# Decoder kernel on one core: the first stage's weight preparation put in another order

## Chip, cores and metric

The kernel runs on one core of a Trainium2 chip. The metric is the device time of one execution in microseconds. Before the change it is 1322.36 us, the median of three runs (1322.25 to 1322.38).

## What is computed

One pre-norm decoder layer over x of 4 x 1024 x 512 in f32: a gated convolution block, a cross-attention block and a top-1 expert block, each added to x. Only the first block matters here. Cut to it, the reference is:

```python
p = hidden_states @ in_proj_w.T             # hidden_states = layernorm(x)
h, gate = (p[..., :I], p[..., I:])          # I = 1024
conv = conv_general_dilated(h, conv_w, ...) # 4 taps, 8 groups
h = (conv + conv_b) * silu(gate)
residual = h
hn = _layernorm(h, ln_g, ln_b)
m = silu(hn @ fc_w.T + fc_b) @ cproj_w.T + cproj_b
return (m + residual) @ out_w.T
```

The weights are prepared once, ahead of the first tile: fc_w is scaled by ln_g, the bias of fc becomes fc_b + fc_w ln_b, and cproj is multiplied into out (w2 = out_w cproj_w).

## The kernel before

All engines have programs of their own that meet at semaphores. The order within an engine is the order in which the code is written, and a transfer is asked for by the engine in whose program it stands (nearly all by SP). The kernel has a first stage (functions `prep_sp`, `prep_pool`, `prep_pe`, `prep_act`, `prep_dve`, lines 315 to 510), then eight tiles of 512 rows of x (`a_sp`, `a_pe`, ...), then the attention and expert stages. Nothing of the tiles can start on TensorE before the first stage has finished all its weights: `prep_pe` ends with waits for all pieces (`p_whi` and `p_wlo` at PIECES).

The first stage splits every f32 weight into two f16 parts. ScalarE writes the high part (line 428), VectorE the low part as weight minus high part (line 469). The pieces, in the order of both engines: eight of fc, two of out, four of cproj, two of conv, one of conv_d (the difference of two convolution taps, made ahead by GpSimd at line 373), four of in. The f16 parts of cproj are written over the f32 values of out, so ScalarE's first cproj piece waits until VectorE has done both out pieces.

TensorE has seven jobs there, one PSUM bank each: FC_B (line 388, fc_w ln_b in f32 as 32 products of a 128 x 128 weight block with one column), FC_G (line 398, 64 products with a column of ones), OUT_B (24 matmuls of 512 columns) and four W2 jobs (96 matmuls of 512 columns). OUT_B needs the low parts of out.

Beside this the first tile of x is normalised in four sub-blocks s = 0 to 3: ScalarE writes the normalised rows `xn` and their f16 high part (lines 191, 194), GpSimd the low part (line 198), and SP asks for two transposing transfers for each s into `xT` (line 178). The buffer for `xn` holds two sub-blocks, so ScalarE's s = 2 waits until the transposes of s = 0 have landed, and s = 3 for those of s = 1. GpSimd's subtraction for conv_d writes over the same buffer (`raw_conv_d` lies in `xn`), so it waits for all eight transposes (`xt_all`).

SP's order before is x, fc (2 transfers of 1 MB), out (2), the first half of cproj, the transposes of s = 0 and 1, the second half of cproj, the transposes of s = 2 and 3, conv (2), in (2 into the fc buffer, after FC_B is done), in (2 into the cproj buffer), small late vectors.

Of the kernel before, what the change touches and what calls it, by code (L numbers as in the profile page):

```python
# [13 lines left out]
P = 128  # L14
# [61 lines left out]
def bass_decoder_kernel(  # L76
# [9 lines left out]
    with top:  # L86
# [150 lines left out]
        ones16 = pb("ones16", [P, 1], F16)  # L237
        raw_conv_d = xn[:, :, :].rearrange("p s d -> p (s d)")
# [32 lines left out]
        FC_B_JOB, FC_G_JOB, OUT_B_JOB, W2_JOB = range(4)  # L271
# [12 lines left out]
        CONV_D_PIECE = CONV_PIECE + CONV_N  # L284
        IN_PIECE = CONV_D_PIECE + 1
        PIECES = IN_PIECE + IN_N

        def piece(n):

            if n < OUT_PIECE:  # L290
                k = n
                return fc_w[:, 0, k, :], fc_w[:, 1, k, :], raw_fc[k], g256[:, k:k + 1]
            if n < CPROJ_PIECE:
                q = n - OUT_PIECE
                hi, lo = [out_w[:, t, 4 * q:4 * q + 4, :].rearrange("p k n -> p (k n)") for t in range(2)]
# [5 lines left out]
            if n < CONV_D_PIECE:  # L301
# [6 lines left out]
            k = n - IN_PIECE  # L308
            return in_w[:, 0, k, :], in_w[:, 1, k, :], raw_in[k], W_SCALE
# [6 lines left out]
        def prep_sp(sp):  # L316
# [9 lines left out]
            for h in range(2):  # L326
                sp.dma_start(raw_cproj[:, half[h], :], cproj_raw[:, half[h], :]).then_inc(landed[f"cproj{h}"], 16)
                for s in (2 * h, 2 * h + 1):
                    transpose_x(sp, 0, s)
            for q in range(CONV_N):  # L330
                sp.dma_start(raw_conv[q], conv_raw[:, q, :]).then_inc(landed[f"conv{q}"], 16)
            sp.wait_ge(p_whi, FC_N)
            sp.wait_ge(p_wlo, FC_N)
            sp.wait_ge(p_job, FC_B_JOB + 1)
            for k in range(2):
                sp.dma_start(raw_in[k], in_wT[k * P:(k + 1) * P, :]).then_inc(landed[f"in{k}"], 16)
            sp.wait_ge(p_whi, CONV_PIECE)
# [10 lines left out]

            sp.wait_ge(p_whi, IN_PIECE)
            sp.wait_ge(p_wlo, IN_PIECE)  # L350
# [25 lines left out]
        def prep_pe(pe):  # L376
# [9 lines left out]
            for c in range(KD):  # L386
                for k in range(KI):
                    mm = pe.matmul(o[:, c:c + 1], raw_fc[k][:, c * P:(c + 1) * P], ln_bv[:, k:k + 1],
                                   start=(k == 0), stop=(k == KI - 1))
# [5 lines left out]
            for c in range(KD):  # L395
                for k in range(KI):
                    for q in range(2):
                        mm = pe.matmul(o[:, c:c + 1], fc_w[:, q, k, c * P:(c + 1) * P], ones16[:, :],
                                       start=(k + q == 0), stop=(k == KI - 1 and q == 1))
            mm.then_inc(p_job, 1)  # L400
# [19 lines left out]
        def prep_act(act):  # L420
# [25 lines left out]
            normalise_x(act, 0, 0, 2)  # L446
            normalise_x(act, 0, 0, 3)
            act.wait_ge(p_wlo, CPROJ_PIECE)
            for n in range(CPROJ_N):
                act.wait_ge(landed[f"cproj{n // 2}"], 16)  # L450
                split(CPROJ_PIECE + n)
            for q in range(CONV_N):
                act.wait_ge(landed[f"conv{q}"], 16)
                split(CONV_PIECE + q)
            act.wait_ge(p_dif, CONV_N)
            split(CONV_D_PIECE)
            for k in range(IN_N):
                act.wait_ge(landed[f"in{k}"], 16)
                split(IN_PIECE + k)
                if k < 2:  # L460
                    w2_hi(k)
            w2_hi(2)
            w2_hi(3)

        def prep_dve(dve):
# [22 lines left out]
            dve.scalar_tensor_tensor(cb16[:, 1, :], cproj_bv, W_SCALE, cb16[:, 0, :], ALU.mult, ALU.subtract)\
               .then_inc(p_vec, 1)
            for n in range(OUT_N):  # L490
                split(OUT_PIECE + n)
            dve.wait_ge(p_job, FC_G_JOB + 1)
            dve.tensor_scalar(fc_g[:, :], job_bank(FC_G_JOB)[:, 0:KD], H_SCALE, None, ALU.mult).then_inc(p_evac, 1)
            for n in range(CPROJ_N):
                split(CPROJ_PIECE + n)
            dve.wait_ge(p_job, OUT_B_JOB + 1)
            dve.tensor_scalar(out_b_row[:, :], job_bank(OUT_B_JOB)[:, :], 1.0 / W_SCALE ** 2, None,
                              ALU.mult).then_inc(p_evac, 1)
            for n in range(CONV_N):
                split(CONV_PIECE + n)  # L500
            split(CONV_D_PIECE)
            for k in range(IN_N):
                split(IN_PIECE + k)
                if k < 2:
                    w2_lo(k)
            w2_lo(2)
            w2_lo(3)
# [1072 lines left out]
```

## Time and profile before

| | |
|---|---|
| median of the runs | 1322.36 us |
| the profiled execution | 1322.27 us |
| its span | 1320.1 us (2.2 us lie around it) |
| TensorE busy | 1281.2 us, 97% |
| VectorE, ScalarE, GpSimd busy | 61%, 43%, 40% |
| first stage, to the first matmul of tile 0 | 60.3 us |

The profile lists a page with busy shares, a timeline of the instructions in order of time, the waits, and the transfers. In the timeline an entry gives its start, its duration, its engine, line, operation, output and inputs, and in brackets how long the engine had been idle and what ended that. Entries that follow one another without a pause are put together (x2, x8).

### The profile page before, as it was taken

How to read it: one execution, taken by the hardware profiler on the slowest of the kernel's cores; microseconds unless marked ns; L12 is line 12 of the kernel's file. 1: busy time of each engine (PE TensorE's matmuls, PEld its weight loads, DVE VectorE, ACT ScalarE, POOL GpSimd, SP SyncE). 2: the span in 40 equal slices, each digit the busy share in tenths (PEclk: the TensorE clock that was granted, in tenths of full speed). 3: DMA queues.
4: the chain of work that ended last, by engine and by line, in shares of the span. 5: the costliest groups of instructions: out<-in, count | busy, mean ns of one | idle time of the engine just before them, and what ended most of it. 6: DMA issues, size and time to landing. Idle time of an engine off the chain costs nothing. (4 is left out here: it accounts for less than half of the span.)

```text
span 1320.1 us, 20511 instructions
## 1 busy us (share of the span) xinstructions
PE 1281.2 (97%) x7124; PEld 675.6 (51%) x7124; DVE 810.5 (61%) x1979; ACT 571.2 (43%) x1408; POOL 521.8 (40%) x529
## 2 busy tenths in 40 slices
PE   4999999999999999999999999999996999999997
PEld 4455455445545544554554554455453555555553
DVE  4866348527536743743763475285675888888876
ACT  4644224314323432431442343144395666666653
POOL 2324303503421430341233035034205777777764
PEclk9999999999999999999999999999998999999999
DMA  8800110110011011011001101102210111112111
GB/s 245 300 34 1 33 65 1 32 65 1 5 28 64 2 32 66 1 22 43 32 1 32 65 1 33 64 1 73 56 65 9 41 57 55 59 49 65 49 41 40
DMA packets 62743, 63.65 MB, mean 48 GB/s; under 512 B 42544, under 2 KB 43312, under 8 KB 60592
## 3 DMA queue, kind: packets, MB, share of 16 engines
q1 hardware_dynamic: 61776, 62.24, 15.3%
q8 instruction: 59, 0.97, 0.3%
q14 instruction: 44, 0.36, 0.1%
q10 hardware_dynamic: 864, 0.08, 0.0%
HBM read 36.09 MB, written 16.78 MB: 40 GB/s over the span
## 5 line engine op out<-in xcount | busy, mean ns | idle before, releaser
L70 PE MATMUL bank<-xT,in_w 128*128 128x512 f16 x512 | 194.0, 379 | 0.2 <-issue 0.2
L72 PE MATMUL bank<-xT,in_w 128*128 128x512 f16 x512 | 194.0, 379 | 0.0
L71 PE MATMUL bank<-xT,in_w 128*128 128x512 f16 x512 | 194.0, 379 | 0.0
L1058 POOL TENSOR_TENSOR hsum<-hh 128x512 f32<-128x512 f32 x8 | 10.2, 1272 | 315.4 <-DVE hh L929 315.4
L1058 POOL TENSOR_TENSOR hsum<-hsum,hh 128x512 f32<-128x512 f32 x48 | 61.1, 1273 | 174.5 <-DVE hh L929 174.5
L801 ACT ACTIVATE work<-bank 128x512 f16<-128x512 f32 x64 | 37.3, 582 | 167.6 <-PE bank L72 167.6
L933 DVE SCALAR_TENSOR_TENSOR hT<-hh,hT 128x512 f16<-128x512 f32 x64 | 73.9, 1155 | 44.5 <-ACT hT L823 44.5
L823 ACT ACTIVATE hT<-hh 128x512 f16<-128x512 f32 x64 | 40.3, 630 | 139.2 <-DVE hh L929 139.2
L70 PE MATMUL bank<-hT,conv_fc_w 128*128 128x512 f16 x256 | 97.0, 379 | 0.0
L71 PE MATMUL bank<-hT,conv_fc_w 128*128 128x512 f16 x256 | 97.0, 379 | 0.0
L72 PE MATMUL bank<-hT,conv_fc_w 128*128 128x512 f16 x256 | 97.0, 379 | 0.0
L70 PE MATMUL bank<-out_w,hT 128*128 128x512 f16 x256 | 97.0, 379 | 0.0
L71 PE MATMUL bank<-out_w,hT 128*128 128x512 f16 x256 | 97.0, 379 | 0.0
L72 PE MATMUL bank<-out_w,hT 128*128 128x512 f16 x256 | 97.0, 379 | 0.0
L976 DVE SCALAR_TENSOR_TENSOR xs<-bank,xs 128x512 f32<-128x512 f32 x32 | 22.1, 691 | 117.6 <-PE bank L72 117.6
L1308 ACT ACTIVATE ex<-sc,mx 128x64 f32<-128x64 f32 x256 | 85.3, 334 | 11.5 <-DVE mx L1436 10.5
L1063 POOL TENSOR_TENSOR qsum<-qsum,sq 128x512 f32<-128x512 f32 x48 | 82.6, 1721 | 0.0
L191 ACT ACTIVATE xn<-xs,nb,rs 128x512 f32<-128x512 f32 x36 | 29.1, 808 | 123.4 <-DMA xT<-xn 98.3
L72 PEld LDWEIGHTS bank<-xT,in_w 128*128 128x128 f16 x512 | 50.0, 98 | 60.5
L70 PEld LDWEIGHTS bank<-xT,in_w 128*128 128x128 f16 x512 | 50.1, 98 | 55.9 <-issue 0.7
L71 PEld LDWEIGHTS bank<-xT,in_w 128*128 128x128 f16 x512 | 50.0, 98 | 55.2
L70 PE MATMUL bank<-work,conv_fc_w 128*128 128x257 f16 (+1 forms) x256 | 69.7, 272 | 1.5 <-DVE tails L908 1.5
(252 smaller groups left out, 3276.8 us busy)
## 6 DMA issues: line engine op xcount, KB each, us to landing
xs<-in_x_dram SPq DMA_DIRECT2D x8, 1024.0 KB, 5.2
x_scratch<-xs SPq DMA_DIRECT2D x8, 1024.0 KB, 3.9
out_dram<-xs SPq DMA_DIRECT2D x32, 256.0 KB, 2.0
xs<-x_scratch SPq DMA_DIRECT2D x24, 256.0 KB, 3.0
stage<-in_fc_wT_dram SPq DMA_DIRECT2D x2, 1024.0 KB, 9.7
raw<-in_out_wT_dram SPq DMA_DIRECT2D x2, 1024.0 KB, 13.8
raw<-in_cproj_w_dram SPq DMA_DIRECT2D x2, 1024.0 KB, 11.0
stage<-in_in_wT_dram SPq DMA_DIRECT2D x2, 1024.0 KB, 10.3
```

The lines of the kernel that those rows point to most:

```text
L70: pe.matmul(out, l_hi, r_hi, start=start and n == 0, stop=False)
L71: pe.matmul(out, l_hi, r_lo, start=False, stop=False)
L72: mm = pe.matmul(out, l_lo, r_hi, start=False, stop=stop and n == last)
L191: act.activation(xf[:, s % 2, :], xs[:, half, s, :], ACT.Identity, bias=nb[:, s:s + 1], scale=rs[:, s:s + 1]).then_inc(xn_done, 1)
L801: act.activation(cv[:, g % 2, 0:2, HALO:HALO + HALF], bank[0][:, :].rearrange("p (i q) -> p q i", q=2), ACT.Copy, scale=P_SCALE / (W_SCALE ...
L823: act.activation(hT[:, 0, q, :], hh[:, q % 2, :], ACT.Copy, scale=H_SCALE / (P_SCALE * W_SCALE)).then_inc(h_hi, 1)
L933: dve.scalar_tensor_tensor(hT[:, 1, g, :], hh[:, g % 2, :], H_SCALE / (P_SCALE * W_SCALE), hT[:, 0, g, :], ALU.mult, ALU.subtract).then_in ...
L976: dve.scalar_tensor_tensor(xs[:, half, s, :], bank[OUT_BANK[s]][:, :], 1.0 / (H_SCALE * W_SCALE), xs[:, half, s, :], ALU.mult, ALU.add).th ...
L1058: pool.tensor_tensor(hsum[:, :], first_h, hh[:, g % 2, :], ALU.add)\
L1063: pool.tensor_tensor(qsum[:, :], first_q, sq[:, g % 2, :], ALU.add)\
L1308: e = act.activation(ex[:, (k - S_AT) % 4, h, :], sc[:, q, h, :], ACT.Exp, scale=-1.0, bias=mx[:, q, h:h + 1], accum_out=su[:, q, h:h + 1])
```

## The change

All of it is in the first stage. (1) FC_B is written in row form: eight f32 matmuls that take one column of ln_b as the stationary operand and stream 512 columns of fc_w, into one output row; VectorE copies the row to `fc_row`, and a new job FC_B_COL turns it back into four columns by four products with a single one. (2) VectorE takes the statistics of x ahead of the small vectors; the sum for the fc bias moves behind the out pieces, `out_b_row` behind the conv pieces. (3) SP asks for the second half of cproj and both halves of conv ahead of the first transposes, and for two of the in transfers between the transposes of s = 1 and s = 2. (4) ScalarE takes the cproj pieces ahead of sub-blocks 2 and 3. (5) ScalarE and VectorE take conv_d after the first two in pieces; three of the four w2 results go to the end.

```diff
+        fc_row = pb("fc_row", [1, MID])
-        FC_B_JOB, FC_G_JOB, OUT_B_JOB, W2_JOB = range(4)
+        FC_B_JOB, FC_G_JOB, FC_B_COL_JOB, OUT_B_JOB, W2_JOB = range(5)
...
-        CONV_D_PIECE = CONV_PIECE + CONV_N
-        IN_PIECE = CONV_D_PIECE + 1
-        PIECES = IN_PIECE + IN_N
+        IN_PIECE = CONV_PIECE + CONV_N
+        CONV_D_PIECE = IN_PIECE + 2
+        PIECES = IN_PIECE + IN_N + 1
...
             for h in range(2):
                 sp.dma_start(raw_cproj[:, half[h], :], cproj_raw[:, half[h], :]).then_inc(landed[f"cproj{h}"], 16)
-                for s in (2 * h, 2 * h + 1):
-                    transpose_x(sp, 0, s)
             for q in range(CONV_N):
                 sp.dma_start(raw_conv[q], conv_raw[:, q, :]).then_inc(landed[f"conv{q}"], 16)
+            for s in range(2):
+                transpose_x(sp, 0, s)
             sp.wait_ge(p_whi, FC_N)
             sp.wait_ge(p_wlo, FC_N)
             sp.wait_ge(p_job, FC_B_JOB + 1)
             for k in range(2):
                 sp.dma_start(raw_in[k], in_wT[k * P:(k + 1) * P, :]).then_inc(landed[f"in{k}"], 16)
+            for s in range(2, SUBS):
+                transpose_x(sp, 0, s)
...
-            for c in range(KD):
-                for k in range(KI):
-                    mm = pe.matmul(o[:, c:c + 1], raw_fc[k][:, c * P:(c + 1) * P], ln_bv[:, k:k + 1],
-                                   start=(k == 0), stop=(k == KI - 1))
+            for k in range(KI):
+                mm = pe.matmul(o[0:1, :], ln_bv[:, k:k + 1], raw_fc[k], start=(k == 0), stop=(k == KI - 1))
...
+            pe.wait_ge(p_evac, FC_B_JOB + 1)
+            pe.wait_ge(p_vec, 1)
+            o = slot(FC_B_COL_JOB)
+            for c in range(KD):
+                mm = pe.matmul(o[:, c:c + 1], fc_row[:, c * P:(c + 1) * P], ones1[0:1, :], start=True, stop=True)
+            mm.then_inc(p_job, 1)
...
             dve.memset(ones1[:, :], 1.0).then_inc(p_vec, 1)
+            for s in range(SUBS):
+                ln_stats(dve, 0, 0, s, 0)
+            ln_var(dve, 0)
             dve.wait_ge(landed["small"], 16 * SMALL)
...
-            dve.wait_ge(p_job, FC_B_JOB + 1)
-            dve.tensor_tensor(fc_bs[:, :], job_bank(FC_B_JOB)[:, 0:KD], fc_bs[:, :], ALU.add).then_inc(p_evac, 1)
...
+            dve.wait_ge(p_job, FC_B_JOB + 1)
+            dve.tensor_copy(fc_row[:, :], job_bank(FC_B_JOB)[0:1, :]).then_inc(p_evac, 1)
...
+            dve.wait_ge(p_job, FC_B_COL_JOB + 1)
+            dve.tensor_tensor(fc_bs[:, :], job_bank(FC_B_COL_JOB)[:, 0:KD], fc_bs[:, :], ALU.add).then_inc(p_evac, 1)
```

How ScalarE's instructions stand around sub-blocks 2 and 3 and conv_d (`raw` is cproj here, `in_w<-stage` the first two in pieces, `w` the w2 results). Before:

```order
L428 ACTIVATE out_w<-raw 128x2048 x2
L191 ACTIVATE xn<-xs,nb,rs 128x512
L194 ACTIVATE xn<-xn 128x512
L191 ACTIVATE xn<-xs,nb,rs 128x512
L194 ACTIVATE xn<-xn 128x512
L428 ACTIVATE raw<-raw 128x1024 x4
L428 ACTIVATE conv_fc_w<-stage 128x2048
L428 ACTIVATE conv_fc_w<-xs 128x2048
L428 ACTIVATE conv_d<-xn 128x2048
L428 ACTIVATE in_w<-stage 128x2048
```

The same place on ScalarE after the change:

```order
L440 ACTIVATE out_w<-raw 128x2048 x2
L440 ACTIVATE raw<-raw 128x1024 x4
L191 ACTIVATE xn<-xs,nb,rs 128x512
L194 ACTIVATE xn<-xn 128x512
L191 ACTIVATE xn<-xs,nb,rs 128x512
L194 ACTIVATE xn<-xn 128x512
L440 ACTIVATE conv_fc_w<-stage 128x2048
L440 ACTIVATE conv_fc_w<-xs 128x2048
L440 ACTIVATE in_w<-stage 128x2048 x2
L440 ACTIVATE conv_d<-xn 128x2048
```

The four cproj pieces moved ahead of the two sub-blocks, and conv_d moved behind two in pieces; VectorE's low parts follow the same order of pieces.

SP's queue of transfers at its start, before:

```order
L325 DMA raw<-in_out_wT_dram 128x4x512 x2
L327 DMA raw<-in_cproj_w_dram 128x4x512
L178 DMA_TRANSPOSE xT<-xn 128x4x128 x4
L327 DMA raw<-in_cproj_w_dram 128x4x512
L178 DMA_TRANSPOSE xT<-xn 128x4x128 x4
L331 DMA stage<-in_conv_wT_dram 128x2048
L331 DMA xs<-in_conv_wT_dram 128x2048
L336 DMA stage<-in_in_wT_dram 128x2048 x2
L340 DMA raw<-in_in_wT_dram 128x2048 x2
```

The same queue after the change:

```order
L330 DMA raw<-in_out_wT_dram 128x4x512 x2
L332 DMA raw<-in_cproj_w_dram 128x4x512 x2
L334 DMA stage<-in_conv_wT_dram 128x2048
L334 DMA xs<-in_conv_wT_dram 128x2048
L178 DMA_TRANSPOSE xT<-xn 128x4x128 x4
L341 DMA stage<-in_in_wT_dram 128x2048 x2
L178 DMA_TRANSPOSE xT<-xn 128x4x128 x4
L347 DMA raw<-in_in_wT_dram 128x2048 x2
```

Three transfers of 1 MB moved ahead of the first four transposes, and two more stand between the first four and the last four.

## Rows read from the trace of the kernel before

**Rows 1.** The page, part 1: busy time, share of the span, instructions.

```profile
PE 1281.2 (97%) x7124; PEld 675.6 (51%) x7124; DVE 810.5 (61%) x1979; ACT 571.2 (43%) x1408; POOL 521.8 (40%) x529
```

**Rows 2.** Timeline of TensorE in the first stage (start, duration, engine, line).

```profile
12.63 13.78 PE L388 MATMUL bank<-vec,stage 128*128 128x1 f32 x64 [12.63 <-DMA stage<-in_fc_wT_dram]
26.27 1.84 PE L398 MATMUL bank<-ones,conv_fc_w 128*128 128x1 f16 x64
32.41 0.59 PE L70 MATMUL bank<-out_w,cb 128*128 128x512 f16 x1 [4.29 <-DVE out_w L469]
...
36.20 0.54 PE L70 MATMUL bank<-out_w,cb 128*128 128x512 f16 x1
...
60.32 0.38 PE L70 MATMUL bank<-xT,in_w 128*128 128x512 f16 x1
```

**Rows 3.** Timeline of VectorE in the first stage.

```profile
26.82 5.44 DVE L469 SCALAR_TENSOR_TENSOR out_w<-raw,out_w 128x2048 f16<-128x2048 f32 x2
...
40.79 2.70 DVE L469 SCALAR_TENSOR_TENSOR conv_fc_w<-stage,conv_fc_w 128x2048 f16<-128x2048 f32 x1 [0.29 <-ACT conv_fc_w L428]
43.41 4.43 DVE L469 SCALAR_TENSOR_TENSOR conv_fc_w<-xs,conv_fc_w 128x2048 f16<-128x2048 f32 x1
...
52.17 0.68 DVE L473 SCALAR_TENSOR_TENSOR w<-bank,w 128x512 f16<-128x512 f32 x1
...
55.57 4.48 DVE L469 SCALAR_TENSOR_TENSOR in_w<-raw,in_w 128x2048 f16<-128x2048 f32 x2
```

**Rows 4.** Timeline of ScalarE in the first stage.

```profile
24.17 0.81 ACT L191 ACTIVATE xn<-xs,nb,rs 128x512 f32<-128x512 f32 x1 [1.45 <-DMA xT<-xn]
25.01 0.63 ACT L194 ACTIVATE xn<-xn 128x512 f16<-128x512 f32 x1
...
32.30 3.90 ACT L428 ACTIVATE raw<-raw 128x1024 f16<-128x1024 f32 x4 [4.05 <-DVE out_w L469]
...
45.73 1.91 ACT L428 ACTIVATE conv_d<-xn 128x2048 f16<-128x2048 f32 x1 [2.48 <-POOL xn L373]
```

**Rows 5.** Timeline of GpSimd: the two subtractions for conv_d.

```profile
38.98 2.36 POOL L373 TENSOR_TENSOR xn<-stage 128x1024 f32<-128x1024 f32 x1 [8.87 <-DMA stage<-in_conv_wT_dram]
41.38 4.31 POOL L373 TENSOR_TENSOR xn<-xs 128x1024 f32<-128x1024 f32 x1
```

**Rows 6.** Timeline of TensorE in tile 0: two f32 products of 512 columns.

```profile
127.96 1.02 PE L678 MATMUL bank<-hsum,ones 128*128 128x512 f32 x2
...
128.82 1.02 PE L678 MATMUL bank<-qsum,ones 128*128 128x512 f32 x2
```

**Rows 7.** Timeline of SP's queue: the transposes of s = 2, then s = 3.

```profile
26.97 2.56 SPq L178 DMA_TRANSPOSE xT<-xn  x2
...
30.20 3.14 SPq L178 DMA_TRANSPOSE xT<-xn  x2
```

**Rows 8.** Transfers: first transpose of s = 0, 2, 3, us from issue to landing.

```profile
xT<-xn SPq DMA_TRANSPOSE x1, 2.6
...
xT<-xn SPq DMA_TRANSPOSE x1, 6.9
...
xT<-xn SPq DMA_TRANSPOSE x1, 4.6
```

**Rows 9.** Stretches: length, VectorE busy (count), granted clock, DMA share, GB/s.

```profile
18.00:19.00 1.00, 1.00 (x2) 1.00 1.04 387
19.00:20.00 1.00, 0.09 (x1) 1.00 0.61 225
```

**Rows 10.** Timeline of TensorE after the tiles, where it had been idle.

```profile
996.17 0.61 PE L70 MATMUL bank<-in_w,xT 128*128 128x512 f16 x1 [3.31 <-DVE sc L1432]
...
998.70 0.57 PE L70 MATMUL bank<-in_w,xT 128*128 128x512 f16 x1
...
1005.86 0.39 PE L70 MATMUL bank<-conv_fc_w,prT 128*128 128x512 f16 x1 [1.24 <-DVE prT L1409]
...
1017.49 0.61 PE L70 MATMUL bank<-conv_fc_w,prT 128*128 128x512 f16 x1 [4.34 <-DVE prT L1409]
```

More of the change, by code:

```diff
@@ L283, in bass_decoder_kernel, with in_piece @@
         CONV_PIECE = CPROJ_PIECE + CPROJ_N
-        CONV_D_PIECE = CONV_PIECE + CONV_N
-        IN_PIECE = CONV_D_PIECE + 1
-        PIECES = IN_PIECE + IN_N
+        IN_PIECE = CONV_PIECE + CONV_N
+        CONV_D_PIECE = IN_PIECE + 2
+        PIECES = IN_PIECE + IN_N + 1
+        def in_piece(k):
+            return IN_PIECE + k + (1 if k >= 2 else 0)
         def piece(n):
@@ L300, in piece @@
                 return hi, lo, raw_cproj[:, q, :].rearrange("p k n -> p (k n)"), W_SCALE
-            if n < CONV_D_PIECE:
+            if n < IN_PIECE:
                 q = n - CONV_PIECE
@@ L307, in piece @@
                 return hi, lo, raw_conv_d, W_SCALE
-            k = n - IN_PIECE
+            k = n - IN_PIECE if n < CONV_D_PIECE else n - IN_PIECE - 1
             return in_w[:, 0, k, :], in_w[:, 1, k, :], raw_in[k], W_SCALE
@@ L347, in prep_sp @@
             sp.dma_start(bo_row[:, :], bo.partition_broadcast(P)).then_inc(landed["late"], 16)
-            sp.wait_ge(p_whi, IN_PIECE)
-            sp.wait_ge(p_wlo, IN_PIECE)
+            sp.wait_ge(p_whi, CONV_D_PIECE + 1)
+            sp.wait_ge(p_wlo, CONV_D_PIECE + 1)
             sp.dma_start(xs[:, 1, :, :], x_v[0, 1]).then_inc(x_landed[1], 16)
@@ L445, in prep_act @@
                 split(OUT_PIECE + h)
-            normalise_x(act, 0, 0, 2)
-            normalise_x(act, 0, 0, 3)
             act.wait_ge(p_wlo, CPROJ_PIECE)
@@ L451, in prep_act @@
                 split(CPROJ_PIECE + n)
+            normalise_x(act, 0, 0, 2)
+            normalise_x(act, 0, 0, 3)
             for q in range(CONV_N):
@@ L454, in prep_act @@
                 split(CONV_PIECE + q)
-            act.wait_ge(p_dif, CONV_N)
-            split(CONV_D_PIECE)
             for k in range(IN_N):
                 act.wait_ge(landed[f"in{k}"], 16)
[L459 to L463, printed above, removed]
+                split(in_piece(k))
+                if k == 1:
+                    act.wait_ge(p_dif, CONV_N)
+                    split(CONV_D_PIECE)
+                    w2_hi(0)
+            for m in range(1, KD):
+                w2_hi(m)
         def prep_dve(dve):
@@ L479, in prep_dve @@
             dve.tensor_scalar(conv_bs[:, :], conv_bv, P_SCALE * W_SCALE, None, ALU.mult).then_inc(p_vec, 1)
-            for s in range(SUBS):
-                ln_stats(dve, 0, 0, s, 0)
-            ln_var(dve, 0)
             for k in range(FC_N):
                 split(FC_PIECE + k)
-            dve.wait_ge(p_job, FC_B_JOB + 1)
-            dve.tensor_tensor(fc_bs[:, :], job_bank(FC_B_JOB)[:, 0:KD], fc_bs[:, :], ALU.add).then_inc(p_evac, 1)
             dve.wait_ge(p_cb, 1)
@@ L493, in prep_dve @@
             dve.tensor_scalar(fc_g[:, :], job_bank(FC_G_JOB)[:, 0:KD], H_SCALE, None, ALU.mult).then_inc(p_evac, 1)
+            dve.wait_ge(p_job, FC_B_COL_JOB + 1)
+            dve.tensor_tensor(fc_bs[:, :], job_bank(FC_B_COL_JOB)[:, 0:KD], fc_bs[:, :], ALU.add).then_inc(p_evac, 1)
             for n in range(CPROJ_N):
                 split(CPROJ_PIECE + n)
+            for n in range(CONV_N):
+                split(CONV_PIECE + n)
             dve.wait_ge(p_job, OUT_B_JOB + 1)
@@ L498, in prep_dve @@
                               ALU.mult).then_inc(p_evac, 1)
-            for n in range(CONV_N):
-                split(CONV_PIECE + n)
-            split(CONV_D_PIECE)
             for k in range(IN_N):
[L503 to L507, printed above, removed]
+                split(in_piece(k))
+                if k == 1:
+                    split(CONV_D_PIECE)
+                    w2_lo(0)
+            for m in range(1, KD):
+                w2_lo(m)
             dve.wait_ge(landed["late"], 16 * LATE)
```

## The prediction, made before the changed kernel was run

> **What bounds the kernel now.** I read the page first. TensorE is busy for 97% of the span [rows 1], so from the first matmul of tile 0 to the end the time is TensorE's own work, and this change does not touch it. What can be won lies ahead of that matmul, which starts at 60.32 [rows 2]; call this time S. Each microsecond of S is a microsecond of the kernel, as long as TensorE's clock stays where it was.
>
> Then the timelines of the first stage, engine by engine. TensorE's rows show one chain: FC_B from 12.63 to 26.41, FC_G, a wait of 4.29 us for the low parts of out, and from 32.41 on no pause up to S [rows 2]. VectorE made these low parts from 26.82 to 32.26, since it stood at the wait for FC_B until then [rows 3]. So FC_B, 13.78 us, is what holds the start up. But a second chain ends beside it: VectorE's last in piece ends at 55.57 + 4.48 = 60.05 [rows 3], only 0.27 us ahead of S. Whatever takes TensorE's chain forward gains no more than VectorE's chain follows.
>
> **FC_B in row form.** An f32 product of 512 columns stands in the trace as two passes. Two such products follow each other at 127.96 and 128.82, so a pass takes 0.43 us [rows 6]. Eight products are 16 passes: 6.9 us at that pace. But the pace belongs to the clock of 2.4 GHz. The first matmuls of OUT_B start 0.43 us apart for f16 and only from 36.20 on at half of that [rows 2]; the granted clock reads 1.00 there, so here I go by the pace, which is that of 1.2 GHz. All 16 passes at the lower level would be 13.8 us, as much as before. Bounds: FC_B ends between 19.7 and 26.5. I take the ramp that OUT_B shows, 3.8 us at half pace (4.5 passes) and the other 11.5 passes at 0.43: 3.8 + 4.95 and 0.1 to drain, so FC_B ends at 21.5. The nearest row for that is OUT_B, as it also streams 512 columns; the old FC_B, one column at a time, never showed the full pace.
>
> The new FC_B_COL has eight passes like the old ones, 13.78 / 64 = 0.215 us each, 1.7 us at most; FC_G costs 1.84 [rows 2]. Both end near 25.1, before the low parts of out are ready (below), and cost nothing. If FC_B took the whole 13.8 us they would still be hidden, behind 5 us of VectorE work.
>
> **VectorE and TensorE up to OUT_B.** The copy of the row out of PSUM is bounded by 0.16 us (the sum that it replaces) and 0.68 (a result of 512 columns out of PSUM [rows 3]); I take the upper one, since time goes by columns and not by partitions: 22.2. The two out pieces took 5.44 us where GpSimd worked beside them; two pieces without that took 4.48 [rows 3]. GpSimd's low parts of s = 2 and 3 now come later, so 26.7 instead of 32.26. Statistics ahead of the small vectors free VectorE earlier, but it then waits for FC_B, and ScalarE for its fc pieces: nothing. OUT_B starts at 26.85, 5.55 us earlier, and with 27.9 us from there to S before [rows 2] TensorE would be ready for tile 0 at **54.8**.
>
> **ScalarE, the transposes and conv_d.** Now the second chain. cproj's high parts wait for the low parts of out, as before: 26.75 to 30.65 (3.90 [rows 4]). Sub-blocks 2 and 3 come only after that, where they came before it. Each takes 1.47 us (24.17 to 25.64 [rows 4]), and s = 2 also needs the transposes of s = 0, which now queue behind three transfers of 1 MB. The transfers asked for so far end at about 19.5; 3.1 MB more at 387 GB/s take 8.1 us [rows 9], to 27.6. A transpose alone landed after 2.6 us; the one that was asked for 1.5 us behind a 1 MB transfer took 6.9, and the third of that group landed at 30.20 + 4.6 = 34.8, 0.9 after the first [rows 7, 8]. That is some 3 us from the end of a copy's data to the first landing, then 0.45 for each. So s = 0 and 1 land at 30.5 to 31.9. ScalarE arrives at 30.65 and loses at most 0.5. It is done with s = 3 at N = 33.7.
>
> Before, SP asked 1.33 us after ScalarE was done with s = 2 (25.64 to 26.97 [rows 4, 7]), the time of GpSimd's low part. So it asks at 33.5 and, 2.56 us a pair [rows 7], for the last transpose at 37.3; alone it lands at 39.9. If the two in transfers are still on the way, which by the same row end near 36.5, the last one lands at about 40.9. VectorE meanwhile: ScalarE's conv pieces begin at N, VectorE's follow at N + 2.0 and end at N + 6.4 = 40.1 (two of 2.2), out_b_row until 40.75 (0.68), then the first in piece.
>
> GpSimd's subtractions need all transposes, and they exclude VectorE's splits. The rows show it [rows 3, 5]: alone a subtraction took 2.36; the second, asked for at 41.38 while VectorE was in a piece until 43.49, ended 2.2 after that, and VectorE's next piece took 4.43 instead of 2.24 (half of the 4.48), ending 2.15 after GpSimd. They take turns, whole instruction by whole instruction.
>
> If the transposes are there by 40.75, GpSimd goes first: subtraction to 42.4, in piece to 44.7, subtraction to 47.0, in piece to 49.3; ScalarE's conv_d high part (1.91 [rows 4]) from 47.1 to 49.0 is hidden behind that. Then conv_d 2.2, one w2 result 0.6, two in pieces 4.48: **S = 56.6**, and 56.7 with a handover. This is VectorE and GpSimd without a pause from 35.7 on. The other three w2 results (0.6 each) now come after S, while TensorE's first output needs 2.6 us; they cost nothing.
>
> Sum: 56.7 - 60.32 = -3.6 us. Against the profiled execution, 1322.27, that is 1318.7; it lies 0.09 below the median, so 1318.8. TensorE then waits from 54.8 to 56.7, 1.9 us. After a wait of 1.24 us it went on at full pace (0.39 us a matmul), after 3.31 and 4.34 us it did not (0.61) [rows 10]; 1.9 lies nearer to the first.
>
> **A rule against the order of transfers.** A transpose behind a copy took 6.9 us, one alone 2.6 [rows 8]. The Trainium skill, page "DMA: Bandwidth & Descriptors", section "Rules for kernel authors", says to issue a transfer early and wait for it late. By that the early conv transfers would be free and the last transpose would land at 39.9; by the row it lands at 40.9. The sum above holds for the one, the first rival for the other.
>
> **Rivals.** (a) *GpSimd comes second, and TensorE cools down.* If the last transpose lands after 40.75, VectorE's first in piece holds the port until 43.0. Then the subtractions end at 45.3 and 49.8, ScalarE's conv_d at 51.75, VectorE's at 54.0, and with 0.6 and 4.48 S is 59.2. VectorE stands idle for 4.3 us of that. TensorE has then waited since 54.8, 4.4 us, and rows 10 show what follows: after 3.31 us six matmuls at half pace (996.17 to 998.70), in OUT_B nine, each losing 0.21 us. That is 1.3 to 1.9 us more, the upper one being nearer since OUT_B is in this stage: 59.2 + 1.9 - 60.32 = +0.8, **1323.1**, slower than before. For it speaks the 6.9 us row; against it that 40.9 and 40.75 are only 0.15 us apart, less than either is known to. The Trainium skill, page "TensorE: Matmul & The Clock Gate", section "Why this matters for your kernels", says to leave no longer idle gaps between bursts of matmuls; rows 10 agree.
>
> (b) *One of the two without the other.* GpSimd second and the clock kept: 59.2, 1321.2. Or GpSimd first and the clock lost: 56.7 + 1.9, 1320.6.
>
> (c) *The row form stays at the lower clock.* One output row uses a single column of the array, and no row of this trace shows whether that counts as work. FC_B ends at 26.5, 5.0 later, and everything behind it shifts with it except the transfers, which have then long landed, so GpSimd goes first: S = 61.7, **1323.7**.
>
> (d) *The full shift.* If VectorE's chain did not bind, S would be 54.8 and the time 1316.8. Against it stands the sum of VectorE's and GpSimd's work behind 35.7.
>
> **How the numbers follow.** Chances: forecast 0.42, (a) 0.29, (b) 0.13, (c) 0.11, (d) 0.05. The forecast's own range is 1318.0 to 1319.9: the ramp may last from 2.5 us, six matmuls [rows 10], to some 5, which moves S by -0.5 to +0.7, and the late landing by 0.5. The range over all cases leaves out (d), and the upper half of (c): 1317.7 to 1324.0. A measurement can tell about 0.2%, 2.6 us, from no change, so faster means below 1319.7: most of the forecast and (d), 0.40. Slower means above 1325.0: (c) together with GpSimd second (S 64, 1326), or a wait that I don't see: 0.08. The rest, 0.52, is no change, though the likeliest single case lies just outside it.
>
> **What would show it.** FC_B's passes: 0.86 us apart at first and 0.43 later, ending at 21.5; (c) if all are 0.86. OUT_B starting at 26.9. The last transpose's landing, as the start of GpSimd's first subtraction: 40 to 40.7 for the forecast, 43 or a stretched first subtraction of 4 us or more for (a). VectorE without a pause ahead of conv_d. TensorE's wait ahead of tile 0: under 2 us and full pace after it, or over 3 and half pace. The prediction is wrong at its root if FC_B's end does not move OUT_B, or if the matmuls of the tiles change.

## The result, and the profile after the change

| | before | after |
|---|---|---|
| median of 9 runs each | 1322.98 us (1321.81 to 1323.61) | 1318.37 us (1317.99 to 1320.04) |
| the profiled execution | 1322.27 us, span 1320.1 | 1320.04 us, span 1318.2 |
| S, start of tile 0's first matmul | 60.32 | 55.63 |

The ratio is 0.9969, with a 95% interval of 0.9959 to 0.9979: faster by 0.31%, 4.6 us between the medians. The forecast was 1318.8. The profiled execution of after is the slowest of its nine; seven of the others lie between 1317.99 and 1318.98. One execution of before and one of experiment 5's kernel took 1693.55 and 1688.83 us, at a mean granted clock of 0.76 and 0.75; they count in the medians below, but in no ratio.

The page of after, part 1, answers [rows 1]; the tiles' work is the same (the 40 instructions that TensorE has fewer are FC_B's 48, less FC_B_COL's 8).

```profile
PE 1279.0 (97%) x7084; PEld 665.0 (50%) x7084; DVE 810.4 (61%) x1980; ACT 571.0 (43%) x1408; POOL 519.6 (39%) x529
```

TensorE's timeline of after (start, duration, engine, line) answers [rows 2], and its last row the first of [rows 6]:

```profile
12.52 8.35 PE L394 MATMUL bank<-stage,vec 128*1 128x512 f32 x16 [12.52 <-DMA stage<-in_fc_wT_dram]
...
22.48 1.05 PE L411 MATMUL bank<-ones,fc_row 1*128 1x1 f32 x8
26.12 0.59 PE L70 MATMUL bank<-out_w,cb 128*128 128x512 f16 x1 [2.60 <-DVE out_w L481]
...
53.14 0.38 PE L72 MATMUL bank<-out_w,raw 128*128 128x512 f16 x1
55.63 0.38 PE L70 MATMUL bank<-xT,in_w 128*128 128x512 f16 x1 [2.11 <-issue]
...
56.37 0.63 PE L70 MATMUL bank<-xT,in_w 128*128 128x512 f16 x1
...
59.69 0.38 PE L72 MATMUL bank<-xT,in_w 128*128 128x512 f16 x1
...
124.95 1.02 PE L692 MATMUL bank<-hsum,ones 128*128 128x512 f32 x2
```

FC_B takes 8.35 us in place of 13.78 and ends at 20.87. OUT_B starts 6.3 us earlier, W2 ends at 53.52, and TensorE waits 2.11 us. S is 4.69 us earlier. But after that wait only the first few matmuls run at full pace, and then about eight start 0.43 us apart instead of 0.215 (56.37 to 59.69): 1.7 us back. So at the first statistics of tile 0 the lead is 127.96 - 124.95 = 3.0 us.

VectorE's timeline of after answers [rows 3], ScalarE's [rows 4], GpSimd's [rows 5], SP's queue [rows 7]:

```profile
20.90 0.68 DVE L501 COPY fc_row<-bank 1x512 f32<-1x512 f32 x1 [0.94 <-PE bank L394]
21.51 4.47 DVE L481 SCALAR_TENSOR_TENSOR out_w<-raw,out_w 128x2048 f16<-128x2048 f32 x2
...
35.12 2.29 DVE L481 SCALAR_TENSOR_TENSOR conv_fc_w<-stage,conv_fc_w 128x2048 f16<-128x2048 f32 x1 [3.38 <-ACT conv_fc_w L440]
...
40.13 8.20 DVE L481 SCALAR_TENSOR_TENSOR in_w<-stage,in_w 128x2048 f16<-128x2048 f32 x2
...
51.05 4.48 DVE L481 SCALAR_TENSOR_TENSOR in_w<-raw,in_w 128x2048 f16<-128x2048 f32 x2
```

```profile
26.01 3.90 ACT L440 ACTIVATE raw<-raw 128x1024 f16<-128x1024 f32 x4 [3.61 <-DVE out_w L481]
...
30.64 0.63 ACT L194 ACTIVATE xn<-xn 128x512 f16<-128x512 f32 x1
31.81 0.81 ACT L191 ACTIVATE xn<-xs,nb,rs 128x512 f32<-128x512 f32 x1 [0.54 <-DMA xT<-xn]
```

```profile
39.37 2.45 POOL L380 TENSOR_TENSOR xn<-stage 128x1024 f32<-128x1024 f32 x1 [4.85 <-issue]
41.79 4.39 POOL L380 TENSOR_TENSOR xn<-xs 128x1024 f32<-128x1024 f32 x1
```

```profile
18.67 9.44 SPq L178 DMA_TRANSPOSE xT<-xn  x4
...
32.85 5.14 SPq L178 DMA_TRANSPOSE xT<-xn  x4
```

VectorE has no pause from 35.12 on, and GpSimd's first subtraction starts at 39.37, 0.76 us ahead of VectorE's first in piece (40.13). From there the two take turns: 8.20 us for two in pieces that need 4.48 alone. ScalarE lost 0.54 us to the transposes.

Where did the rest of the lead go? Stretches of before and of after (start and end, length, busy time and count of TensorE, its weight loads, VectorE, ScalarE and GpSimd, then granted clock, DMA share, GB/s); before first:

```profile
54.00:66.00 12.00, 12.00 (x58) 5.41 (x56) 9.36 (x13) 5.18 (x8) 4.08 (x4) 1.00 0.53 170
...
1300.00:1316.00 16.00, 11.35 (x82) 5.99 (x80) 10.23 (x41) 4.38 (x11) 7.16 (x11) 1.00 0.09 34
```

```profile
54.00:66.00 12.00, 10.37 (x41) 4.42 (x42) 5.19 (x12) 4.04 (x8) 4.94 (x4) 0.86 0.73 257
66.00:912.00 846.00, 844.41 (x4470) 439.95 (x4469) 456.16 (x941) 293.26 (x562) 254.28 (x191) 1.00 0.10 29
...
1300.00:1316.00 16.00, 10.44 (x66) 4.83 (x64) 8.23 (x31) 2.13 (x6) 7.99 (x11) 0.88 0.09 33
```

Through the tiles the clock is whole, and the lead stays. In the last stretch this execution of after fell to half pace once more (0.88), where before's did not: about eight matmuls again, some 1.7 us. The spans end 1.9 us apart. The runs say how often such things happen: the seven of after at 1318.98 or less have a mean granted clock of 0.993 to 0.994, the two at 1319.78 and 1320.04 have 0.992 and 0.991. So most executions lost less to the clock than the profiled one. Which of its drops they were spared isn't shown, as they have no trace.

### The profile page after: what moved, and what is told of

Read it like the earlier page. It is cut to its first block and busy times, and to the rows that moved or that the text cites. A ratio compares the mean times of both kernels' runs of the same rounds, so it can differ in the third digit from the quotient of the medians.

```text
span 1318.2 us, 20433 instructions
## 1 busy us (share of the span) xinstructions
PE 1279.0 (97%) x7084; PEld 665.0 (50%) x7084; DVE 810.4 (61%) x1980; ACT 571.0 (43%) x1408; POOL 519.6 (39%) x529
```

## The experiments

All ran beside the kernel before, in three sets (experiments 1 to 4, 5 to 8, 9 to 11), in which its medians were 1322.88, 1322.45 and 1322.37 us. S, FC_B's end (its start plus its duration) and TensorE's wait ahead of tile 0 are from each kernel's one profile.

| kernel | median us (n) | ratio, 95% interval | FC_B's end | S | S minus FC_B's end | wait | pace in tile 0 |
|---|---|---|---|---|---|---|---|
| after, as above | 1318.37 (9) | 0.9969, 0.9959 to 0.9979 | 20.87 | 55.63 | 34.8 | 2.11 | half, after the first few |
| row form alone | 1324.91 (11) | 1.0020, 1.0011 to 1.0029 | 21.67 | 60.18 | 38.5 | 5.51 | half at first |
| order alone | 1323.16 (11) | 1.0003, 0.9994 to 1.0013 | 26.39 | 60.53 | 34.1 | 1.23 | full |
| GpSimd made second | 1323.66 (11) | 1.0009, 1.0000 to 1.0018 | 22.28 | 59.26 | 37.0 | 3.63 | half at first |
| wait filled | 1319.62 (11) | 0.9974, 0.9964 to 0.9983 | 22.41 | 57.60 | 35.2 | none | full |
| conv asked for later | 1322.85 (12) | 1.0001, 0.9993 to 1.0010 | 21.97 | 58.81 | 36.8 | 3.72 | half at first |
| conv_d ahead of in | 1323.56 (10) | 1.0009, 1.0000 to 1.0018 | 21.90 | 58.80 | 36.9 | 3.79 | half at first |
| s = 2, 3 ahead of cproj | 1322.15 (10) | 1.0007, 0.9998 to 1.0016 | 21.33 | 60.07 | 38.7 | 1.80 | full |
| FC_B at full pace | 1320.97 (11) | 0.9988, 0.9980 to 0.9997 | 19.58 | 56.37 | 36.8 | 3.31 | half at first |
| after, once more | 1318.82 (7) | 0.9975, 0.9964 to 0.9986 | 21.30 | 55.96 | 34.7 | 1.96 | half, after the first few |
| first subtraction early | 1318.35 (8) | 0.9971, 0.9961 to 0.9982 | 21.10 | 55.22 | 34.1 | 1.37 | full |
| three edits together | 1316.72 (5) | 0.9961, 0.9947 to 0.9975 | 19.63 | 54.31 | 34.7 | 1.21 | full |

**1. The row form alone**, in the order of before:

```diff
--- before
-            for c in range(KD):
-                for k in range(KI):
-                    mm = pe.matmul(o[:, c:c + 1], raw_fc[k][:, c * P:(c + 1) * P], ln_bv[:, k:k + 1],
-                                   start=(k == 0), stop=(k == KI - 1))
+            for k in range(KI):
+                mm = pe.matmul(o[0:1, :], ln_bv[:, k:k + 1], raw_fc[k], start=(k == 0), stop=(k == KI - 1))
...
+            dve.tensor_copy(fc_row[:, :], job_bank(FC_B_JOB)[0:1, :]).then_inc(p_evac, 1)
...
```

> The kernel before with part 1 alone: FC_B in row form, the row copy and FC_B_COL; SP's order, ScalarE's order and conv_d's place are those of before. Theory of two chains: FC_B ends near 21 and OUT_B starts near 27, but conv is still asked for at 33.4 behind the transposes, so VectorE's conv pieces still start near 40.8 and its last in piece still ends near 60. TensorE has W2 done near 54.5 and waits some 5 us ahead of tile 0, which costs it half pace for some 8 matmuls there. First matmul of tile 0 at 60, time 1.5 us above the kernel before (0 to +2.5). Rival, that FC_B alone held the start up and the order is decoration: first matmul of tile 0 near 55.5 and 3 to 5 us below before.

TensorE's timeline, then VectorE's and ScalarE's, of the row form alone:

```profile
27.01 0.59 PE L70 MATMUL bank<-out_w,cb 128*128 128x512 f16 x1 [2.68 <-DVE out_w L475]
...
60.18 0.59 PE L70 MATMUL bank<-xT,in_w 128*128 128x512 f16 x1 [5.51 <-issue]
```

```profile
40.81 2.71 DVE L475 SCALAR_TENSOR_TENSOR conv_fc_w<-stage,conv_fc_w 128x2048 f16<-128x2048 f32 x1 [5.04 <-ACT conv_fc_w L434]
```

```profile
38.87 1.91 ACT L434 ACTIVATE conv_fc_w<-stage 128x2048 f16<-128x2048 f32 x1 [5.14 <-DMA stage<-in_conv_wT_dram]
```

OUT_B moves from 32.41 to 27.01, and S by 0.14. What TensorE gains it spends waiting, since ScalarE's conv piece waits 5.14 us for its transfer and VectorE 5.04 behind that. This is the second chain, and it hangs on the transfer that it hung on before the change, too, where ScalarE's conv piece started at the same time:

```profile
38.84 1.91 ACT L428 ACTIVATE conv_fc_w<-stage 128x2048 f16<-128x2048 f32 x1 [2.65 <-DMA stage<-in_conv_wT_dram]
```

The 5.51 us of waiting then cost the clock. The kernel is 2.0 us slower than before: the row form is no gain by itself.

**2. The order alone**, with the old FC_B of single columns:

```diff
--- after
-            for k in range(KI):
-                mm = pe.matmul(o[0:1, :], ln_bv[:, k:k + 1], raw_fc[k], start=(k == 0), stop=(k == KI - 1))
+            for c in range(KD):
+                for k in range(KI):
+                    mm = pe.matmul(o[:, c:c + 1], raw_fc[k][:, c * P:(c + 1) * P], ln_bv[:, k:k + 1],
+                                   start=(k == 0), stop=(k == KI - 1))
...
```

> The changed kernel with the old FC_B (32 products with one column), parts 2 to 5 kept. Theory of two chains: both hang on FC_B's end, 5.5 us later than in the changed kernel, so OUT_B starts near 31.5 and tile 0 near 60.5 to 61; TensorE's wait ahead of tile 0 is again 1.5 to 2 us. Time within -0.5 to +2 us of before, 4 to 5.5 us above the changed kernel. Rival, that the early transfers make the gain: first matmul of tile 0 near 56 to 57 and 3 to 4 us below before.

VectorE's timeline of it, the last in pieces:

```profile
55.95 4.48 DVE L475 SCALAR_TENSOR_TENSOR in_w<-raw,in_w 128x2048 f16<-128x2048 f32 x2
```

The out pieces take 4.48 in place of 5.44 [rows 3], without GpSimd beside them, but everything hangs on FC_B's end at 26.39, and S stays at 60.53: no change. The whole change brings -4.6 us; of its two halves the one brings +2.0, the other nothing that can be measured.

**3. GpSimd made second.** One wait holds the first subtraction until VectorE has taken the first in piece; this is rival (a) by force:

```diff
--- after
+            pool.wait_ge(p_wlo, IN_PIECE + 1)
```

> The changed kernel with one more wait: GpSimd's first subtraction for conv_d waits until VectorE has done the first in piece (its low part). This makes the case of the first rival. Theory that the two take turns and that VectorE and GpSimd bind the start: GpSimd starts near 42.4 in place of 39.4, its second subtraction ends 2.2 us later, VectorE stands idle ahead of conv_d for some 4 us, tile 0 starts near 58 (+2.3 to +2.6). The clock is lost ahead of tile 0 as in the changed kernel or for a matmul or two more: time +2.3 to +3 us on the changed kernel. Rival, that TensorE's own chain binds and VectorE has slack: no change in tile 0's start.

GpSimd's timeline, then VectorE's and TensorE's:

```profile
43.41 4.18 POOL L381 TENSOR_TENSOR xn<-stage 128x1024 f32<-128x1024 f32 x1 [8.12 <-DVE in_w L482]
```

```profile
51.87 2.29 DVE L482 SCALAR_TENSOR_TENSOR conv_d<-xn,conv_d 128x2048 f16<-128x2048 f32 x1 [6.48 <-ACT conv_d L441]
```

```profile
59.26 0.58 PE L70 MATMUL bank<-xT,in_w 128*128 128x512 f16 x1 [3.63 <-issue]
```

Rival (a) gave S = 59.2 and 1323.1; measured are 59.26 and 1323.66. The wait holds GpSimd behind both in pieces, where (a) had a subtraction between them; so VectorE stands idle for 6.48 us ahead of conv_d and not for 4.3, but the turns add up to the same S. TensorE waits 3.63, and the clock goes at once. The whole gain is lost.

**4. TensorE's wait filled** with nine matmuls behind W2 whose results nobody uses:

```diff
--- after
+            pe.wait_ge(p_evac, FC_B_COL_JOB + 1)
+            for k in range(9):
+                pe.matmul(job_bank(FC_B_COL_JOB)[:, :], out_w[:, 0, k % KI, 0:P], out_w[:, 0, k % KI, :], start=True, stop=True)
```

> The changed kernel with nine more f16 matmuls of 512 columns (results unused) behind W2 on TensorE, which fill 1.9 us of its wait of 2.1 us ahead of tile 0. Theory that this wait costs the clock: no matmul of tile 0 at half pace (eight in the profile of the changed kernel, 0.21 us each), time -1.7 us on the changed kernel if its usual runs lose the clock there as its profile does; half of that or less if many of them keep it. Rival, that the half pace has nothing to do with the wait: the half pace stays and the time does not change.

TensorE's timeline, the filler and the first row of tile 0, then GpSimd's and VectorE's:

```profile
55.66 2.11 PE L431 MATMUL bank<-out_w 128*128 128x512 f16 x9
57.60 0.38 PE L70 MATMUL bank<-xT,in_w 128*128 128x512 f16 x1
```

```profile
40.90 2.35 POOL L380 TENSOR_TENSOR xn<-stage 128x1024 f32<-128x1024 f32 x1 [5.46 <-issue]
```

```profile
41.04 8.70 DVE L484 SCALAR_TENSOR_TENSOR in_w<-stage,in_w 128x2048 f16<-128x2048 f32 x2
```

All of tile 0 keeps this row's pace: the wait is what costs it. But the time is 1319.62, not below after's. In the profiled execution (1320.05) FC_B took 9.85 us where after's took 8.35, and the filler overran the last in piece (56.95) by 0.65 us; so S came 1.97 us later than in after, which is about what a whole tile 0 gives back. Of the eleven runs seven are above 1319.4 with a granted clock of 0.992; where these lost their time isn't shown. What a whole tile 0 is worth in the median this run doesn't settle.

**5. conv asked for behind the transposes** of s = 0 and 1, so that these queue behind one transfer of 1 MB and not three:

```diff
--- after
-            for q in range(CONV_N):
-                sp.dma_start(raw_conv[q], conv_raw[:, q, :]).then_inc(landed[f"conv{q}"], 16)
             for s in range(2):
                 transpose_x(sp, 0, s)
+            for q in range(CONV_N):
+                sp.dma_start(raw_conv[q], conv_raw[:, q, :]).then_inc(landed[f"conv{q}"], 16)
```

> The changed kernel with one thing undone in SP's queue: conv is asked for behind the transposes of s = 0 and 1, not ahead of them (it still stands ahead of in and of s = 2 and 3). Theory of two chains: conv lands some microseconds later but is wanted only near 33, and the transposes of s = 0 and 1 land earlier, so ScalarE no longer waits 0.5 us for them ahead of s = 3. Tile 0 starts 34.3 to 35 us after FC_B's end, as in the changed kernel (34.8); time within 1 us of the changed kernel. Rival, that conv ahead of the transposes is what the gain rests on: ScalarE waits for conv, and tile 0 starts 2 us or more later.

GpSimd's timeline, then VectorE's, ScalarE's f16 part of s = 2, and SP's queue:

```profile
40.78 4.30 POOL L380 TENSOR_TENSOR xn<-stage 128x1024 f32<-128x1024 f32 x1 [5.80 <-issue]
```

```profile
40.59 6.64 DVE L481 SCALAR_TENSOR_TENSOR in_w<-stage,in_w 128x2048 f16<-128x2048 f32 x2
51.41 2.29 DVE L481 SCALAR_TENSOR_TENSOR conv_d<-xn,conv_d 128x2048 f16<-128x2048 f32 x1 [4.18 <-ACT conv_d L440]
```

```profile
31.75 0.63 ACT L194 ACTIVATE xn<-xn 128x512 f16<-128x512 f32 x1
```

```profile
33.96 5.12 SPq L178 DMA_TRANSPOSE xT<-xn  x4
```

A surprise, and the most telling experiment. ScalarE no longer waits for transposes, but GpSimd comes 0.19 us behind VectorE (40.78 against 40.59): the first subtraction takes 4.30 instead of 2.45, VectorE waits 4.18 ahead of conv_d, S is 58.81, and all 4 us are gone. That is rival (a) without force. Two of the runs are at 1319.3, which a tie that falls the other way would give, but no trace shows it.

Most of this can be read from the rows. In after, VectorE comes to the first in piece 9.49 us after ScalarE began the f16 part of s = 2 (30.64 to 40.13), here 8.84 us after it (31.75 to 40.59), as in experiments 2 and 4. The 0.65 us between come from ScalarE's wait of 0.54 us for the transposes of s = 1: it held back the conv pieces, and VectorE with them, but not the transposes of s = 2, which GpSimd waits for. So the wait that looked like a loss was most of GpSimd's lead of 0.76 us. Without it the lead is 0.14 us in experiment 4. Here GpSimd also had to wait longer for the last transposes: it starts 6.82 us after SP began to ask for them (33.96 to 40.78), in after 6.52 (32.85 to 39.37), and that makes 0.14 ahead into 0.19 behind. Why they took 0.3 us longer isn't shown.

**6. conv_d ahead of the in pieces** (part 5 undone):

```diff
--- after
-        IN_PIECE = CONV_PIECE + CONV_N
-        CONV_D_PIECE = IN_PIECE + 2
+        CONV_D_PIECE = CONV_PIECE + CONV_N
+        IN_PIECE = CONV_D_PIECE + 1
...
```

> The changed kernel with part 5 undone: ScalarE and VectorE take conv_d ahead of the four in pieces, as before the change. Theory that VectorE and GpSimd bind the start: VectorE has nothing to do from the end of out_b_row near 40 until GpSimd and ScalarE have delivered conv_d near 46 to 47, and does 2.2 + 0.6 + 9 us after that. Tile 0 starts near 58 to 59 (37 to 38 us after FC_B's end in place of 34.8), time 2 to 4 us above the changed kernel, close to before. Rival, that FC_B alone sets the start: no change.

VectorE's timeline, the low part of conv_d:

```profile
47.00 2.29 DVE L481 SCALAR_TENSOR_TENSOR conv_d<-xn,conv_d 128x2048 f16<-128x2048 f32 x1 [6.40 <-ACT conv_d L440]
```

Without the two in pieces as cover VectorE waits 6.40 us for GpSimd and ScalarE. S is 58.80. Part 5 is needed.

**7. Sub-blocks 2 and 3 ahead of cproj** (part 4 undone):

```diff
--- after
+            normalise_x(act, 0, 0, 2)
+            normalise_x(act, 0, 0, 3)
...
-            normalise_x(act, 0, 0, 2)
-            normalise_x(act, 0, 0, 3)
```

> The changed kernel with part 4 undone: ScalarE does sub-blocks 2 and 3 ahead of the cproj pieces. Theory: with the new order of transfers the transposes of s = 0 and 1 land near 30 to 32, so ScalarE stands idle from 22.5 to 30 and starts cproj near 33 in place of 26; conv and everything behind it come 3 to 4 us later. Tile 0 starts near 59 to 60, time 3 to 5 us above the changed kernel, at or above before. Rival, that ScalarE's order costs nothing as VectorE is the slower one: within 1 us of the changed kernel.

ScalarE's timeline, then TensorE's:

```profile
29.48 0.81 ACT L191 ACTIVATE xn<-xs,nb,rs 128x512 f32<-128x512 f32 x1 [7.05 <-DMA xT<-xn]
...
33.23 3.88 ACT L440 ACTIVATE raw<-raw 128x1024 f16<-128x1024 f32 x4
```

```profile
35.69 0.39 PE L70 MATMUL bank<-out_w,raw 128*128 128x512 f16 x1 [2.22 <-DVE raw L481]
...
36.97 0.63 PE L72 MATMUL bank<-out_w,raw 128*128 128x512 f16 x1
...
60.07 0.38 PE L70 MATMUL bank<-xT,in_w 128*128 128x512 f16 x1 [1.80 <-issue]
```

ScalarE stands 7.05 us for the transposes, cproj comes at 33.23 instead of 26.01, TensorE runs dry once in the middle, and S is 60.07. Part 4 is what hides the late transposes that part 3 makes. Four of the ten runs are at 1324.46 to 1326.38, the other six at 1321.51 to 1322.30; what sets them apart isn't shown. The two pauses also serve the question of the clock, below.

**8. FC_B at full pace from its start**: 38 matmuls on zeros, without use, ahead of FC_B.

```diff
--- after
+            pool.memset(conv_d[:, 0, 0:2, :, :].rearrange("p g k o -> p (g k o)"), 0.0).then_inc(p_const, 1)
...
+            pe.wait_ge(p_const, 3)
+            warm = conv_d[:, 0, :, :, :].rearrange("p g k o -> p (g k o)")
+            for k in range(38):
+                pe.matmul(job_bank(FC_B_JOB)[:, :], warm[:, 0:P], warm[:, 0:512], start=True, stop=True)
```

> The changed kernel with 38 more f16 matmuls of 512 columns (zeros, results unused) on TensorE from about 2 us on, while it waits for fc, so that FC_B begins at the full pace. Theory that the row form's cost hangs on the clock and that the second chain follows FC_B until the transposes bind: all 16 passes 0.43 us apart, FC_B ends near 19.6 in place of 20.9 to 22.4, tile 0 starts near 55 to 55.6 (the transposes of s = 1 hold ScalarE until 31.8 as in the changed kernel's profile). Time 0.5 to 1.5 us below the changed kernel's median and the spread of its runs smaller. Rival, that a one-column operand keeps the clock low or that FC_B's end no longer matters: no change.

TensorE's timeline, then ScalarE's:

```profile
12.55 7.03 PE L399 MATMUL bank<-stage,vec 128*1 128x512 f32 x16 [1.09 <-DMA stage<-in_fc_wT_dram]
...
56.37 0.58 PE L70 MATMUL bank<-xT,in_w 128*128 128x512 f16 x1 [3.31 <-issue]
```

```profile
30.86 0.81 ACT L191 ACTIVATE xn<-xs,nb,rs 128x512 f32<-128x512 f32 x1 [1.77 <-DMA xT<-xn]
```

The 16 passes take 7.03 us, 0.44 each, the pace of [rows 6]: a single output row does run at the level of 2.4 GHz, so rival (c) is out. But S does not come earlier, as was expected, since ScalarE now waits 1.77 us for s = 2: the transposes behind three transfers of 1 MB are the next limit. SP also took 10.81 us to ask for the first four in this execution, 9.44 in after; why isn't shown. TensorE has the surplus, waits 3.31 us, runs at half pace from the first matmul, and the kernel is slower than after.

**9. After, once more**, unaltered, to see a second profile of it:

> The changed kernel once more, unaltered, for a second profile beside the runs of the next two. The first profile was of an execution at 1320.0 us, and most of its runs lay near 1318.3. Theory that the two chains follow FC_B's end, which varies with the clock (20.9 to 22.4 in the profiles so far), and that some executions keep the clock ahead of tile 0: tile 0 starts 34.3 to 35 us after FC_B's end, and the half pace in tile 0 may be there or not, with the execution's time 1.5 to 2 us lower where it is not. Median 1318 to 1320. Rival, that the median of 1318.4 was that chip's alone: above 1320.5.

TensorE's timeline:

```profile
55.96 0.38 PE L70 MATMUL bank<-xT,in_w 128*128 128x512 f16 x1 [1.96 <-issue]
...
56.95 0.63 PE L71 MATMUL bank<-xT,in_w 128*128 128x512 f16 x1
```

The same picture: after a wait of 1.96 us the first few matmuls at full pace, then about eight at half. Again the profiled execution (1320.69) was the slowest of its kernel, with a granted clock of 0.991, and four of the others have 0.994 and 1318.02 to 1318.82.

**10. The first subtraction early.** It overwrites the f32 rows of x, which only GpSimd still reads, for the low parts; the f16 rows, which the transposes read, go to the second one. So the first now waits for the low parts, and the second alone for the transposes:

```diff
--- after
-            xt_all(pool, 0)
+            pool.wait_ge(xl_done, SUBS)
...
+                if q == 1:
+                    xt_all(pool, 0)
```

> The changed kernel with one wait moved: GpSimd's first subtraction for conv_d writes only over the half of xn that no transpose reads, so it waits for its own low parts alone, and only the second waits for the transposes. Theory that the order of GpSimd and VectorE at the first in piece decides by tenths of a microsecond (GpSimd 0.1 to 0.3 us ahead in four profiles, 0.2 behind in one, at a price of 2.4 us): now the first subtraction runs near 34.6 to 37, while VectorE waits or just behind, and the order at the in piece costs nothing any more. Tile 0 starts 33.8 to 34.6 us after FC_B's end in every execution; median 0 to 1 us below the changed kernel and no runs 2 us or more above it for this cause. Rival, that the work of both is the bound however it is cut: same start, same time.

GpSimd's timeline, then TensorE's, then a stretch (columns as above):

```profile
34.63 2.36 POOL L382 TENSOR_TENSOR xn<-stage 128x1024 f32<-128x1024 f32 x1
39.60 3.96 POOL L382 TENSOR_TENSOR xn<-xs 128x1024 f32<-128x1024 f32 x1 [2.60 <-issue]
```

```profile
55.22 0.38 PE L70 MATMUL bank<-xT,in_w 128*128 128x512 f16 x1 [1.37 <-issue]
```

```profile
54.00:66.00 12.00, 10.79 (x52) 5.09 (x53) 7.79 (x17) 5.17 (x10) 5.13 (x4) 1.00 0.70 243
```

The first subtraction is done 5 us ahead of the first in piece, and the second starts 2.3 us ahead of it (41.87): the tie is gone. TensorE waits 1.37 us and keeps its pace (1.00 where after shows 0.86). The median is 1318.35 beside 1318.82 for after in the same set, and the intervals overlap: whatever the tie and tile 0's clock cost the usual run of after is small.

**11. Three edits together**: the early subtraction, conv behind the transposes, FC_B at full pace (the edits of 10, 5 and 8).

> Three edits together on the changed kernel: the first subtraction early as in the half-early kernel, conv asked for behind the transposes of s = 0 and 1, and 38 unused matmuls ahead of FC_B. Theory that the start is the later of FC_B's chain, the transposes and the sum of VectorE's and GpSimd's work: FC_B ends at 19.6, the transposes no longer hold ScalarE, tile 0 starts near 54 to 54.5. TensorE is ready near 52.5, and whether it keeps the clock over 1.5 to 2 us is open. Time 1 to 2.5 us below the changed kernel. Rival, that the transposes still bind, as they did in the kernel with the unused matmuls alone: tile 0 at 55.5 or later, no gain.

TensorE's timeline:

```profile
54.31 0.38 PE L70 MATMUL bank<-xT,in_w 128*128 128x512 f16 x1 [1.21 <-issue]
```

FC_B ends at 19.63, and this time S follows, to 54.31, at full pace. 1316.72 us is 5.65 below before and 2.1 below after (1318.82 in the same set), and each of its five runs is below each of after's seven there. Two edits that lost by themselves stand in the best kernel: conv behind the transposes frees ScalarE for the faster FC_B, and the early subtraction removes the tie that undid it in experiment 5.

## Why the prediction was right, and where it was not

**FC_B in row form: right, slightly too slow.** Forecast to end at 21.5, it ended at 20.87; over the kernels with the row form and no filler ahead it ends between 20.87 and 22.41, so the ramp differs from one execution to the next. FC_B_COL took 1.05 us and was hidden. The copy took 0.68, as taken.

**VectorE and TensorE up to OUT_B: right, and TensorE was ready earlier than forecast.** OUT_B at 26.12 (26.85), W2's end at 53.52 (54.8): 0.7 from the start, the rest in the main since OUT_B ran at half pace for less time (full from 28.97 on, 2.9 us after its start; before 3.8 [rows 2]).

**The second chain: right in its shape.** ScalarE lost 0.54 to the transposes (at most 0.5), GpSimd came first, and VectorE ran without a pause into the last in piece. S was 55.63 and not 56.7. Some 0.6 of this is the earlier start of VectorE's run (35.12 for 35.7), and 0.4 is that the two in pieces and the second subtraction between them took 6.5 us from the end of the first subtraction (41.82 to 48.33) and not 6.9. The lead of 0.7 us for GpSimd, which lets it begin beside out_b_row, was in the sum already; that it came out as 0.76 hung on ScalarE's wait (experiment 5), for which the sum has about 0.1 us.

**The rule against the row: both in part.** The last transposes had landed by 39.37; the rule's 39.9 was nearer than the row's 40.9, also when counted from SP's first ask: 6.5 us, against 6.4 and 7.4. The Trainium skill, page "DMA: Bandwidth & Descriptors", section "Rules for kernel authors", advises early transfers and late waits, and for the last four the trace agrees. For the first four the row held: behind the three copies they cost ScalarE 0.54 us in after, 1.77 once FC_B was faster, and none with conv behind them (experiments 8 and 5).

**The step that failed: the clock after TensorE's wait.** I put 1.9 us nearer to the 1.24 that kept the pace than to the 3.31 that lost it. The wait came as 2.11 and 1.96 us, and both profiles lost it: the first few matmuls at full pace, then about eight at half, 1.7 us, a term that the sum had at nothing. In the profiled execution this took back more than the 1.07 us that S was better than forecast: the lead on entering the statistics is 3.0, against the 3.6 of the sum. The medians, 4.6 and 3.6 below before in the two sets of runs, stand on executions with a higher granted clock than the profiled ones; that these kept the pace in tile 0 is argued from that clock and not shown. So it is in part luck that the median of the first set lies 0.4 us from the forecast: the sum had S 1.07 us too late and no loss of clock.

**The rivals.** (b) in its second half, GpSimd first and the clock lost, is what both profiled executions did: 1320.6 by the sum, 1320.04 and 1320.69 measured, with S about 1 us earlier than in the sum and the clock lost once more at the end. (a) was priced right, and sits closer to the forecast than its chance said: after's margin is 0.76 us, that of experiment 4 only 0.14 (40.90 against 41.04), and in experiment 5 the order flipped at -0.19. S minus FC_B's end is 34.1 to 34.8 with GpSimd first and nothing else in the way, 36.8 to 37.0 with it second or conv_d first: the order costs 2.0 to 2.9 us, and the clock follows. The Trainium skill, page "SBUF — State Buffer", section "SBUF: two separate sides", says that the port shared by the two engines is a lock: whoever starts first has it for its whole instruction. The rows agree: 2.45 us for the subtraction that started first, 4.30 for the one that started 0.19 us too late. (c) is refuted by experiment 8. (d), S = 54.8, did not come: VectorE's chain binds, and only with three further edits S was 54.31.

**What stays open.** Why the last transposes took 0.3 us longer in experiment 5; which clock drops the usual runs of after are spared; and why the filled wait brought no gain in the median.

## What to carry to other kernels

When two chains end within a few tenths of each other, shortening one of them yields a wait and not time, and the wait can cost the clock on top: part 1 alone lost 2.0 us. Cost such a change on all chains together, and look for ties: where two engines meet at one resource, note the margin by which the right one comes first, and what it costs if it comes second. A tie of 0.2 us that is worth 4 us is better removed, by letting the early part of the work wait for less, than left to luck. And ask of every wait what it holds apart: the one that experiment 5 removed had kept the right engine first.

## What the runs showed of the hardware that I had not expected

- The clock can fall behind a pause and not in it. After waits of 2.11, 1.96 and 2.22 us (after, its second profile, experiment 7) the first two, three and four matmuls still took 0.38 to 0.40 us each, and then about eight started 0.43 us apart. Ahead of tile 0 nothing was lost after 1.80, 1.37, 1.23 and 1.21 us, and after 3.31 us and more the first matmul was already slow. The length of the pause alone does not decide: behind the tiles the first matmul after a wait of 3.31 us took 0.61 us in before [rows 10] and 0.39 in after (at 993.11).
- A product with one column of stationary weights, streaming 512 columns in f32, reaches 0.44 us a pass (7.03 us for 16, experiment 8), the pace of 2.4 GHz. OUT_B behind it started at half pace all the same, as it did in every profile.
- Asking for transposes takes SP longer when transfers of 1 MB stand ahead of them: 9.44 us for the first four behind three such transfers, 5.24 behind one (experiment 5), 5.14 for the last four in after.
